# Attention and mixture of experts: gates carried beside the rows, and a gather that adds

### What is the reference?

```python
Q = x @ Wq.T + bq;  K = x @ Wk.T + bk;  V = x @ Wv.T + bv
attn = softmax(where(causal, Q @ K.T * scale, -inf))
x = layernorm(x + attn @ V)

scores = softmax(xt @ gate_w.T)
_, idx = top_k(scores + gate_bias, 2)
weights = take_along_axis(scores, idx, axis=1)
for e in range(8):
    gate_e = sum(where(idx == e, weights, 0.0), axis=1)
    h = silu(xt @ w1[e].T) * (xt @ w3[e].T)
    y = y + gate_e[:, None] * (h @ w2[e].T)
z = silu(xt @ sw1.T) * (xt @ sw3.T) @ sw2.T
x = layernorm(x + y + z)
```

### What was edited?

1. `x1` lies in rows of 130 elements, `[gate 0 | x1 | gate 1]`. The scatter of the first choice writes elements 0 to 128 (gate 0 and the row), that of the second elements 1 to 129 (the row and gate 1), so that a row of `xs_scratch` has 520 bytes, one of its two outer elements is the gate and the other stays zero. The slots are numbered in elements (times 130), and a scatter waits for its chunk's gates.
2. VectorE adds the two outer elements of each loaded group (`row_gates_of`, 14 small calls). ScalarE scales the experts' product by that when it takes it from PSUM: one call per tile instead of one copy per group.
3. The second gather of a tile adds in the DMA to what the first one wrote (`compute_op=ALU.add`), and waits for its landing; the gathers go four first ones, four second ones, chunk by chunk. VectorE adds `y_back` to the shared part once for several tiles in place of two scaled passes per tile.
4. The reciprocal root of the first norm is taken for several tiles at once (13 calls instead of 16). For tiles 0 to 7 that of the second norm goes from GpSimd to ScalarE's Sqrt (with a table load after the last silu) and a Newton step on VectorE; GpSimd has three calls left instead of five.
5. The zeros that are spread are 1690 columns instead of 2080.
6. The orders of TensorE, ScalarE and VectorE are laid anew. `ranks(0)` and other rank products stand further ahead; `down(6)`, the last product of the first unit, stands behind `up(7)`.

```diff
-    M_USES = [..., "k11", "q11", "v11", "rank0", "x1T1",
+    M_USES = [..., "k11", "rank0", "q11", "v11", "x1T1",
-    FACTORS = [(0, 8), (8, 12), (12, 14), (14, 15), (15, 16)]
+    FACTORS = [(8, 12), (12, 14), (14, 16)]
+    ACT_FACTORS = [(0, 8)]
+    FACTORS1 = [(0, 1), (1, 2), (2, 3), (3, 4), (4, 5), (5, 6), (6, 7), (7, 8), (8, 10), (10, 12), (12, 14), (14, 15), (15, 16)]
...
             def scatter(f, t):
+                pool.wait_ge(gates_ready, f + 1)
                 pool.wait_ge(slots_ready, f + 1)
...
                     nc.gpsimd.indirect_dma_start(
-                        xs_dram[f // 2], bass.IndirectOffsetOnAxis(slots[:, f, k, t:t + 1], 0),
-                        x1[:, CT * f + t, :], None).then_inc(scattered[UNIT_OF[f]], 16)
+                        xs_dram[f // 2].rearrange("r d -> (r d)").unsqueeze(1),
+                        bass.IndirectOffsetOnAxis(slots[:, f, k, t:t + 1], 0),
+                        x1_gates[:, CT * f + t, k:k + D + 1], None, element_offset=k).then_inc(scattered[UNIT_OF[f]], 16)
-            def gather(f, t):
+            def gather(f, t, k):
...
+                if k:
+                    pool.wait_ge(gathered[f][t][0], 16)
+                nc.gpsimd.indirect_dma_start(
+                    y_back[:, CT * f + t, :], None, ys_dram[u],
+                    bass.IndirectOffsetOnAxis(rows_y[:, k, f, t:t + 1], 0),
+                    compute_op=ALU.add if k else ALU.bypass).then_inc(gathered[f][t][k], 16)
...
             def y_group_out(n):
...
-                w = tiles_of(n)
-                nc.scalar.copy(y_out[:, n % YRING, 0:w, :].rearrange("p t d -> p (t d)"),
-                               ps_z[:, 0:P * w]).then_inc(z_free, 1)
+                act.wait_ge(row_gates_ready, n + 1)
+                for t in range(tiles_of(n)):
+                    last = nc.scalar.activation(y_out[:, n % YRING, t, :], ps_z[:, P * t:P * (t + 1)], ACT.Identity,
+                                                scale=row_gates[:, n, t:t + 1])
+                last.then_inc(z_free, 1)
...
-            def routed_by(f, k, t0, t1, src, step):
+            def routed_sum(f, t0=0, t1=CT, to=False):
                 for t in range(t0, t1):
-                    g = CT * f + t
-                    last = nc.vector.scalar_tensor_tensor(y2[:, g, :], y_back[:, f, t, k, :],
-                                                          gates[:, f, k, t:t + 1], src[:, g, :], ALU.mult, ALU.add)
+                    dve.wait_ge(gathered[f][t][1], 16)
...
+                made(nc.vector.tensor_tensor(y2[:, g0:g1, :], y_back[:, g0:g1, :], (y2 if to else x1)[:, g0:g1, :],
+                                             ALU.add), ("routed", f, t1 - 1))
+            def row_gates_of(n):
+                w = tiles_of(n)
+                dve.wait_ge(x_loaded[n % RING], 16 * x_loads(n))
+                nc.vector.tensor_tensor(row_gates[:, n, 0:w], x_in[:, n % RING, 0:w, 0], x_in[:, n % RING, 0:w, W - 1],
+                                        ALU.add).then_inc(row_gates_ready, 1)
+            def half_sd2_tiles(k):   # ScalarE: sqrt(v / 4 + eps / 4)
+            def newton2_inverse(k), newton2_ratio(k), newton2_root(k), newton2_factor(k):   # VectorE
...
             up(6)
             down(5)
-            transpose_x_in(6)
+            up(7)
+            down(6)
+            up(8)
             transpose_x_in(7)
-            down(6)
-            up(7)
-            up(8)
             down(0)
```

More of the change, by code:

```diff
@@ L100, in attention_moe_block @@
     MEANS = [(t0, t1) for t0, t1 in STATS if any(a <= t0 and t1 <= b for a, b in ACT_PARTS)]
+    VARS = [part for part in STATS if part not in MEANS]
     def upto_last(calls, part):
@@ L130, in x_loads @@
         return sum(1 if more_no(k) is None else tiles_of(k) for k in range(n % RING, n + 1, RING))
-    xs_dram = [nc.dram_tensor(f"xs_scratch{b}", (REGION, D), f32, kind="Internal").ap() for b in range(B)]
+    xs_dram = [nc.dram_tensor(f"xs_scratch{b}", (REGION, W), f32, kind="Internal").ap() for b in range(B)]
     ys_dram = [nc.dram_tensor(f"ys_scratch{u}", ((E + MORE[u]) * P, D), f32, kind="Internal").ap() for u in range(NU)]
@@ L197, in attention_moe_block @@
         gated = sb("gated", [P, NCH, TOPK, CT, E])
-        gates = sb("gates", [P, NCH, TOPK, CT])
+        gates = [x1_gates[:, CT * f:CT * (f + 1), 0:W:W - 1].rearrange("p t k -> p k t") for f in range(NCH)]
+        row_gates = sb("row_gates", [P, NR, CT])
         slot_no = sb("slot_no", [P, NCH, CT, E])
@@ L413, in _ @@
                                     base=0, pattern=[[1, E], [-1, E]], channel_multiplier=0).then_inc(consts_ready, 1)
-            rstd1_tile(1)
-            rstd1_tile(2)
-            rstd1_tile(3)
             xs_with_bv(2)
+            rstd1_tiles(0)
             xs_with_bv(3)
[L419 to L422, removed]
+            rstd1_tiles(1)
+            rstd1_tiles(2)
+            rstd1_tiles(3)
+            rstd1_tiles(4)
+            rstd1_tiles(5)
+            rstd1_tiles(6)
+            rstd1_tiles(7)
             scatter(0, 0)
@@ L446, in _ @@
             scatter(3, 3)
[L447 to L462, removed]
+            gather(0, 0, 0)
+            gather(0, 1, 0)
+            gather(0, 2, 0)
+            gather(0, 3, 0)
+            gather(0, 0, 1)
+            gather(0, 1, 1)
+            gather(0, 2, 1)
+            gather(0, 3, 1)
+            gather(1, 0, 0)
+            gather(1, 1, 0)
+            gather(1, 2, 0)
+            gather(1, 3, 0)
+            gather(1, 0, 1)
+            gather(1, 1, 1)
+            gather(1, 2, 1)
+            gather(1, 3, 1)
+            gather(2, 0, 0)
+            gather(2, 1, 0)
+            gather(2, 2, 0)
+            gather(2, 3, 0)
+            gather(2, 0, 1)
+            gather(2, 1, 1)
+            gather(2, 2, 1)
+            gather(2, 3, 1)
+            gather(3, 0, 0)
+            gather(3, 1, 0)
+            gather(3, 2, 0)
+            gather(3, 3, 0)
+            gather(3, 0, 1)
+            gather(3, 1, 1)
+            gather(3, 2, 1)
+            gather(3, 3, 1)
             rstd2_tiles(0)
@@ L685, in _ @@
             silu_step(21)
+            nc.scalar.activation(act_dummy[:, 4:5], warm[:, 0:1], ACT.Sqrt)
+            half_sd2_tiles(0)
             centred(1)
@@ L745, in norm1_mean, with norm1_var @@
                 nc.vector.bn_aggr(mv1[:, ORDER[g], :], stats[:, ORDER[g], :]).then_inc(mv1_ready, 1)
[L747 to L750, removed]
+            def norm1_var(k):
+                t0, t1 = FACTORS1[k]
+                dve.wait_ge(mv1_ready, t1)
+                nc.vector.tensor_scalar(ve1[:, t0:t1], mv1[:, t0:t1, 1], EPS, None, ALU.add).then_inc(var1_ready, 1)
             def norm1_apply(g):
-                dve.wait_ge(rstd1_ready, g + 1)
+                dve.wait_ge(rstd1_ready, 1 + next(k for k, (t0, t1) in enumerate(FACTORS1) if g < t1))
                 t = ORDER[g]
@@ L838, in gates_sum @@
                 after(("gated", f))
-                made(nc.vector.tensor_reduce(gates[:, f], gated[:, f], AX.X, ALU.add), ("gates", f))
+                nc.vector.tensor_reduce(gates[f], gated[:, f], AX.X, ALU.add).then_inc(gates_ready, 1)
             def slots_no(f):
@@ L1054, in _ @@
             shared_by = {}
-            def routed_by(f, k, t0, t1, src, step):
+            def routed_sum(f, t0=0, t1=CT, to=False):
                 for t in range(t0, t1):
-                    g = CT * f + t
-                    last = nc.vector.scalar_tensor_tensor(y2[:, g, :], y_back[:, f, t, k, :],
-                                                          gates[:, f, k, t:t + 1], src[:, g, :], ALU.mult, ALU.add)
-                made(last, (step, f, t1 - 1))
-                for t in range(t0, t1 - 1):
-                    done[step, f, t] = done[step, f, t1 - 1]
-            def routed_first(f, t0=0, t1=CT, to=False):
-                after(("gates", f))
-                for t in range(t0, t1):
-                    dve.wait_ge(gathered[f][t][0], 16 * (TOPK if f < NCH - 1 else 1))
+                    dve.wait_ge(gathered[f][t][1], 16)
                     if to:
                         shared_there(f, t)
-                routed_by(f, 0, t0, t1, y2 if to else x1, "first")
-            def routed_second(f, t0=0, t1=CT):
-                for t in range(t0, t1):
-                    if f == NCH - 1:
-                        dve.wait_ge(gathered[f][t][1], 16)
-                    after(("first", f, t))
-                routed_by(f, 1, t0, t1, y2, "routed")
+                g0, g1 = CT * f + t0, CT * f + t1
+                made(nc.vector.tensor_tensor(y2[:, g0:g1, :], y_back[:, g0:g1, :], (y2 if to else x1)[:, g0:g1, :],
+                                             ALU.add), ("routed", f, t1 - 1))
+                for t in range(t0, t1 - 1):
+                    done["routed", f, t] = done["routed", f, t1 - 1]
+            def row_gates_of(n):
[3 more added lines that the diff above has]
```

(252 more changed lines are left out.)

379 lines of the change are left out of this document (164 added, 215 removed).

### What does the profiler show before the change?

The page is one execution under the profiler, slowest core; times in us unless marked ns, Lnnn a source line. Parts: engine busy times, 40 slices in busy tenths (PEclk is TensorE's granted clock), DMA queues, the critical chain, the costliest instruction groups (busy, mean ns, idle before and its releaser), DMA issues.

```text
span 146.0 us, 2921 instructions
## 1 busy us (share of the span) xinstructions
PE 127.4 (87%) x863; PEld 101.1 (69%) x863; DVE 98.7 (68%) x436; ACT 68.2 (47%) x144; POOL 82.2 (56%) x115
## 2 busy tenths in 40 slices
PE   6899999999999999887999999898999999985000
PEld 2366767687877679764999997887999857545000
DVE  5134818988778988786977775472447675898850
ACT  3056553654454547904596454240655441520720
POOL 4000620920467797786771377378777777777740
PEclk9999999999999999999999999999999999999855
DMA  3899999999101111117544736577565365122072
GB/s 89 273 325 310 350 429 413 422 431 415 73 25 56 36 36 60 55 36 215 156 134 139 207 126 205 161 207 201 129 162 146 112 179 133 54 54 54 18 221 69
DMA packets 24560, 25.24 MB, mean 173 GB/s; under 512 B 2272, under 2 KB 21600, under 8 KB 23520
## 3 DMA queue, kind: packets, MB, share of 16 engines
q1 hardware_dynamic: 15056, 17.11, 35.0%
q0 software_dynamic: 2048, 4.20, 10.2%
q10 hardware_dynamic: 7440, 3.75, 8.9%
HBM read 9.91 MB, written 15.14 MB: 172 GB/s over the span
## 4 chain that ended last, share of the span: by engine, by line
PE 62%; POOL 9%; DMA 8%; DVE 6%; issue 6%; SPq 4%; ACT 2%; DVEq 0%; POOLq 0%
PE ps_s L1586 13%; PE ps_s L1480 11%; PE ps_z L1518 10%; POOL y_back L392 8%; PE ps_z L1609 7%; PE ps_t L1495 5%; DMA watt<-in_w_att_dram 3%; PE ps_m L1451 3%; DMA x_in<-xs_scratch 3%; PE ps_m L1532 3%; PE ps_t L1556 2%; SPq L312 2%; PE ps_m L1455 2%; DMA y_back<-ys_scratch,rows_y 2%; SPq L307 2%
## 5 line engine op out<-in xcount | busy, mean ns | idle before, releaser
L381 POOL DMA_INDIRECT xs_scratch<-x,slots x32 | 31.4, 982 | 15.0 <-issue 8.3
L392 POOL DMA_INDIRECT y_back<-ys_scratch,rows_y x32 | 31.1, 972 | 11.9 <-issue 11.9
L357 POOL TENSOR_TENSOR rstd<-ve,minus_half 128x1 f32<-128x1 f32 x16 | 9.0, 568 | 29.2 <-DVE ve L750 29.1
L1011 DVE TENSOR_TENSOR h<-silu,ps_s 128x512 f32<-128x512 f32 (+1 forms) x22 | 14.6, 665 | 13.1 <-ACT silu L528 8.5
L528 ACT ACTIVATE silu<-ps_s 128x512 f32<-128x512 f32 (+1 forms) x22 | 12.9, 585 | 20.0 <-PE ps_s L1579 12.2
L1518 PE MATMUL ps_z<-v,pT 128*128 128x128 f32 x144 | 19.3, 280 | 0.5 <-DVE xs L736 0.5
L1518 PEld LDWEIGHTS ps_z<-v,pT 128*128 128x128 f32 x144 | 17.5, 192 | 3.3 <-ACT pT L501 1.7
L1480 PE MATMUL ps_s<-kT,qT 128*128 128x512 f32 (+3 forms) x48 | 18.3, 493 | 0.0
L494 ACT ACTIVATE probs<-ps_s,negmax 128x128 f32<-128x128 f32 (+7 forms) x16 | 11.9, 743 | 7.9 <-DVE negmax L704 7.8
L704 DVE TENSOR_REDUCE negmax<-ps_s 128x1 f32<-128x128 f32 (+7 forms) x16 | 12.0, 751 | 5.1 <-PE ps_s L1482 5.1
L1579 PE MATMUL ps_s<-x1T,ws 128*128 128x512 f32 x32 | 14.8, 596 | 0.0
(11 more groups left out here) (138 smaller groups left out, 222.7 us busy)
## 6 DMA issues: line engine op xcount, KB each, us to landing
xs_scratch<-y_back SPq DMA_DIRECT2D x2, 4160.0 KB, 20.6
ys_scratch<-y_out ACTq DMA_DIRECT2D x11, 256.0 KB, 2.6
x_in<-xs_scratch SPq DMA_DIRECT2D x29, 64.0 KB, 2.1
x_in<-xs_scratch SPq DMA_DIRECT2D x6, 256.0 KB, 3.4
out_dram<-xs SPq DMA_DIRECT2D x3, 256.0 KB, 2.4
ys_scratch<-y_out ACTq DMA_DIRECT2D x3, 192.0 KB, 3.4
xT<-in_xT_dram SPq DMA_DIRECT2D x2, 256.0 KB, 4.7
xT<-in_xT_dram SPq DMA_DIRECT2D x1, 512.0 KB, 8.8
```

The costliest lines, as they stand in the source:

```text
L381: nc.gpsimd.indirect_dma_start(xs_dram[f // 2], bass.IndirectOffsetOnAxis(slots[:, f, k, t:t + 1], 0), x1[:, CT * f + t, :], None).then_in ...
L392: nc.gpsimd.indirect_dma_start(y_back[:, f, t, k, :], None, ys_dram[u], bass.IndirectOffsetOnAxis(rows_y[:, k, f, t:t + 1], 0)).then_inc(g ...
L1011: nc.vector.tensor_tensor(h[:, h_place(j), 0:w], silu[:, j % 2, 0:w], ps_s[:, j % 2, C:C + w], ALU.mult).then_inc(h_ready, 1)
```

### What were the times without the change?

| | |
|---|---|
| median of 3 runs | 148.73 us (148.38 to 148.99) |
| the profiled execution | 147.75 us, its span 146.0 us |
| granted clock of TensorE, mean | 0.971 |
| TensorE busy | 127.4 us (87%) |
| VectorE busy | 98.7 us (68%) |
| GpSimd busy | 82.2 us (56%) |
| ScalarE busy | 68.2 us (47%) |
| DMA moved | 25.24 MB |

### What was predicted before the run?

GpSimd's 32 back-to-back gathers were taken to bound the end; 148.7 - 0.3 (start) - 1.3 (tail) + 0.2 (ScalarE) + 0.2 (wider rows) = 147.5, taken as 147.1 us for a freer VectorE; range 143.6 to 151.0.

### Did it help?

Change in run time: +5.8%.

The changed kernel takes 157.28 us (median of 4 runs, 156.25 to 158.02) against 148.56 us of the kernel before on the same chip: ratio 1.058, 95% interval 1.0503 to 1.0657. It is 8.7 us slower, outside the range, on the side that was named as the strongest other one.

What follows compares the result with a forecast made beforehand.

Steps and rivals of the forecast that it cites:

- the strongest other one: An adding gather costs GpSimd more to describe or lands later: 0.2 us on each of sixteen, 150.3 us; slower 0.30.
- the price of an adding gather: GpSimd's end: 32 gathers kept, back to back, one per 1.25 us, adding ones counted like plain ones.
- The wait of an adding gather for its partner: GpSimd's gathers: an adding one goes out four gathers after its partner, 5 us against a 2.5 us landing: no wait.
- The start of the gathers: GpSimd's first gather, at 94.66 us before: moves by about -0.3 us, a sooner first half against a later last product.
- The work of the first half: Ahead of the gathers: three roots of some 0.55 us vanish, second scatter begins sooner; 1.5 to 2 us less.
- The order of the products: First unit's last product stands behind a shared product (1.8 us) instead of one transposition (0.44 us): +1.4 us.
- ScalarE's calls: ScalarE's output: four calls, estimated 1.3 us for 0.59, fourteen times, mostly hidden by TensorE's work: +0.2 us.
- Wider rows: Shifted row stores of 516 bytes and wider loads: +0.2 us.
- The tail: After the last landing: three roots instead of five, one add instead of two joining passes per tile: -1.3 us.

### Why was the prediction wrong?

The kernel was forecast at 147.1 us (143.6 to 151.0) and took 157.28 us.

**The failed step: the price of an adding gather.** The prediction saw rightly that GpSimd's 32 gathers back to back set the end, but it counted every gather at the 1.25 us of a plain one, the adding ones too. It named a dearer adding gather as the way to a slower kernel, at 0.2 us each. No row stood behind either price, for the kernel before has no adding DMA. In the changed kernel GpSimd spends 1.55 us on an adding gather and 0.95 us on a plain one, and 0.30 us between them; so each costs 0.6 us more, three times the 0.2 us. The sixteen adding ones lengthen the train from 39.6 to 48.2 us, and the landing at its end grew from 2.47 to 3.40 us.

**This is the main cause, and it is shown.** With VectorE's sum of the first chunk of tokens placed later in both, adding gathers took 157.19 us and plain ones with a buffer and an add more took 148.32 us: 8.9 us for the addition in the DMA, against 8.7 us that the whole change lost. The adding gather alone, put into the kernel before, made it 161.73 us (one run) against 148.4 us; there it lengthened the train by 9.2 us, and another 4.6 us came behind it, where TensorE waited for VectorE, and VectorE for late gathers. The Trainium skill, DMA: Bandwidth & Descriptors, section "SWDGE vs HWDGE vs iDMA", says that adding up during a DMA is possible from GpSimd only. All sixteen adding gathers are issued there in these traces, on the engine that bounds the end, and no run has one from another queue. The Trainium skill, DMA: Bandwidth & Descriptors, section "Anatomy of one DMA", calls the generation of descriptors small and variable. If the time that a gather keeps GpSimd busy is that, it is not small here: 0.95 us for a plain one of 64 KB and 1.55 us for an adding one, 40.4 us for all 32.

**A second cause lay ready under the first.** In VectorE's fixed order the sum of the first chunk waits 6.7 us for its gathers, and TensorE stands idle 5.0 us behind it. With adding gathers, moving that sum away changed nothing (157.19 against 157.28 us): a hole of 4.2 us opened at the next chunk's sum instead, and GpSimd waited for neither. With plain gathers and the sum as laid the kernel took 151.7 us, and moving the sum away took off another 3.4 us, to 148.32 us. The prediction did not look at where the new order puts this sum. Because the two run side by side, undoing only the addition gives back 5.6 of 8.7 us, and would have put a third of the loss on other parts.

**The wait of an adding gather for its partner, forecast as none: right.** No gap in the changed train is longer than 0.31 us after its first gather. The Trainium skill, DMA: Bandwidth & Descriptors, section "Two DMAs through the same engine are not ordered", asks that the issuing engine wait for the first DMA's semaphore before it issues one that depends on it; no run here left this wait out.

**The start of the gathers, forecast 0.3 us sooner: wrong, 2.26 us later in the profiled executions.** The work of the first half was to be done 1.5 to 2 us sooner. The second chunk's scatter began 0.9 us sooner (52.86 against 53.72 us) and the first shared product 0.7 us (64.15 against 64.87 us), but the third chunk's scatter 0.5 us later (67.63 against 67.15 us). The last product of the first unit began 1.0 us later (88.94 against 87.97 us). ScalarE emptied it 1.3 us later (90.69 against 89.39 us), and from there to the first gather it was 6.2 us instead of 5.3 us, while the store on that way landed in 5.3 us instead of 4.4 us. The order of the products was charged with 1.4 us (with the 1.72 us that the chain before has for the shared product it is 1.3 us). With the product put ahead of the shared one, it waited 0.89 us for ScalarE and began no sooner (89.31 against 89.39 us), so there the order was not the limit. ScalarE's calls were charged with 0.2 us. Four of them take 1.14 us where one copy takes 0.59 us, and with one copy per group in their place the gathers began at 95.57 us instead of 96.5 to 97.4 us, so they probably took 0.9 to 1.8 us of the start. Why the store landed later was not tried.

**Wider rows, charged 0.2 us: no cost seen.** A scatter keeps GpSimd busy 0.98 us in the mean, before and after, and lands in 2.3 us instead of 2.2 us; no run put the narrow rows back alone.

**The tail, forecast 1.3 us shorter: right in size.** From the last landing to the end it is 7.75 us instead of 9.24 us, 1.5 us less. Fewer roots, one add in place of two scaled passes and the sooner first eight tiles were not tried one by one, so the agreement of the sum may be luck.

**What the rest of the change is worth.** With plain gathers and the sum later, the kernel ties with the one before (148.32 us, ratio 1.0002, interval 0.9966 to 1.0039). In its trace the gathers start 1.8 us later, take 0.3 us less from first to last, and the end follows 11.0 us after the last issue instead of 11.7 us: the shorter end pays for a part of the later start.

### What carries over to other kernels?

Ask for each step that a change moves into a DMA which engine issues it, and whether that engine is the one whose train ends the kernel: here the addition in the DMA freed VectorE of 3.0 us of busy time (94.8 us with plain gathers, 91.8 us with adding ones), most of it beside the path, and gave GpSimd 9.5 us (78.7 to 88.2 us), nearly all of it on the path. When one cost is undone and only a part of the loss comes back, look in the new chain for a wait that the first cost had hidden, before blaming the other parts; two edits tried alone and together tell it. And look whether an edit that should remove a wait only moved it: a time that stays the same then says little, and the timeline of the bounding engine decides. A sum that waits for a slow producer belongs behind the steps that another engine waits for, in an order that is fixed.

### What did the runs show of the hardware?

- An indirect gather of 128 rows of 512 bytes that adds to SBUF took GpSimd 1.53 to 1.60 us in nearly all cases, a plain one mostly 0.94 to 0.99 us, in the old order as in the new. The landings that ended the gathers took 3.40 us (with adding) and 2.47 us (plain).
- With sixteen adding gathers the software queue had 3840 packets instead of 2048, so 112 more for each. Packets under 2 KB grew by 2048 (21600 to 23648), 128 for each adding gather, one per row; those from 2 to 8 KB fell by 256 (3200 to 2944, from plain gathers to adding ones in the changed kernel), 16 for each. So an adding gather moves each row in a packet of its own, and a plain one puts its 64 KB into 16 packets. That this is why it takes longer to issue would fit, and was not tried.
- Row stores of 516 bytes at an offset of 0 or 4 bytes cost GpSimd the same as 512 bytes (0.96 us) and landed in 2.3 us (before 2.2 us).
- After the hole of 5.0 us the granted clock of TensorE fell, and 16 products took 3.14 us instead of 1.95 us; over 110 to 125 us it was 0.77 in the mean after, between the levels of 1.2 and 2.4 GHz, and 1.00 before, where TensorE was busy throughout. With the first chunk's sum later it was 0.99 there and 0.78 over 125 to 140 us, behind the hole of 4.2 us at 121 us. Neither fall put a gap into the gathers, so neither shows in the time of the kernel with adding gathers.
